# Chunk 0 of a two-layer interaction network: rows picked by TensorE instead of read back from scratch

**Profiler page.** How to read it: one execution, slowest core, us unless ns; L and a number is a source line. 1 busy time by engine, 2 the same in 40 slices (tenths; PEclk the granted TensorE clock), 3 DMA queues, 4 the chain that set the end, 5 groups by cost and what they waited for, 6 DMA issues and landing times.

```text
span 350.6 us, 2989 instructions; the slowest of 8 cores (344.1 to 350.6 us)
## 1 busy us (share of the span) xinstructions
PE 318.8 (91%) x940; PEld 171.0 (49%) x940; DVE 273.9 (78%) x267; ACT 117.8 (34%) x166; POOL 83.7 (24%) x68
## 2 busy tenths in 40 slices
PE   1906675999999999999999999999999999999987
PEld 0402232546455455564554555555454546565746
DVE  1121749999898989898989899898989898979410
ACT  1012111252516161626142424443242425264112
POOL 2736256834424343334150000000000000000000
PEclk9967896999999999999999999999999999999996
DMA  7578776885647484848393829271627341120000
GB/s 184 134 191 216 233 252 224 234 238 176 216 167 219 123 270 128 265 115 274 115 300 90 270 80 287 60 259 65 217 94 229 98 141 31 13 47 2 0 0 0
DMA packets 23379, 54.85 MB, mean 156 GB/s; under 512 B 5475, under 2 KB 11188, under 8 KB 19396
## 3 DMA queue, kind: packets, MB, share of 16 engines
q1 hardware_dynamic: 15284, 42.63, 39.2%
q10 hardware_dynamic: 6032, 10.98, 10.0%
q0 software_dynamic: 2048, 1.05, 2.6%
HBM read 44.16 MB, written 2.10 MB: 132 GB/s over the span
## 4 chain that ended last, share of the span: by engine, by line
PE 41%; DVE 31%; issue 10%; DMA 10%; ACT 3%; SPq 2%; ACTq 1%; DVEq 1%
PE pz L694 25%; DVE P L420 19%; DVE Plo L430 8%; DMA x_scratch<-XG 5%; PE pz L689 4%; DMA xrot<-x_scratch 3%; PE pz L685 3%; PE pz L686 3%; DMA w0x<-in_w0x 2%; DVE h L458 1%; ACT h1f_rows L581 1%; ACT h L580 1%; PE pz L784 1%; ACTq L261 1%; SPq L261 1%
## 5 line engine op out<-in xcount | busy, mean ns | idle before, releaser
L420 DVE TENSOR_TENSOR P<-xrot,hrep 128x1024 f32<-128x1024 f32 x128 | 151.8, 1219 | 0.5 <-DMA hrep<-hT_rows 0.5
L694 PE MATMUL pz<-P,W1f 128*128 128x512 f32 x320 | 147.1, 598 | 1.8 <-DVE P L420 1.8
L387 POOL DMA_INDIRECT XG<-in_table,ids_t x64 | 83.5, 1304 | 100.5 <-DVE P L420 87.8
L545 ACT CAST Phi<-P 128x1024 fp32r<-128x1024 f32 x48 | 50.3, 1047 | 149.8 <-DVE P L420 146.9
L694 PEld LDWEIGHTS pz<-P,W1f 128*128 128x128 f32 x320 | 59.9, 191 | 69.2 <-issue 66.2
L694 PE MATMUL pz<-P,W0f 128*128 128x512 f32 x128 | 66.0, 644 | 12.1 <-DVE P L420 12.1
L430 DVE TENSOR_TENSOR Plo<-P,Phi 128x1024 fp32r<-128x1024 f32 x48 | 58.5, 1219 | 6.7 <-ACT Phi L545 6.7
L420 DVE TENSOR_TENSOR P<-xrot,xrep 128x1024 f32<-128x1024 f32 x32 | 38.9, 1219 | 25.7 <-DMA xrot<-x_scratch 25.7
L685 PE MATMUL pz<-Phi,W1lo 128*128 128x512 f32 x96 | 55.6, 580 | 0.0
L694 PEld LDWEIGHTS pz<-P,W0f 128*128 128x128 f32 x128 | 26.1, 205 | 35.5 <-issue 19.6
L689 PE MATMUL pz<-Plo,W1hi 128*128 128x512 f32 x96 | 31.5, 410 | 7.5 <-DVE Plo L430 7.5
(11 more groups left out here) (62 smaller groups left out, 139.0 us busy)
## 6 DMA issues: line engine op xcount, KB each, us to landing
xrot<-x_scratch SPq DMA_DIRECT2D x30, 1024.0 KB, 6.0
hrep<-hT_rows ACTq DMA_DIRECT2D x32, 256.0 KB
xrep<-x_scratch SPq DMA_DIRECT2D x16, 256.0 KB
x_scratch<-XG SPq DMA_DIRECT2D x58, 32.0 KB
xrot<-x_scratch SPq DMA_DIRECT2D x2, 768.0 KB
W1f<-in_w ACTq DMA_DIRECT2D x1, 1024.0 KB
XG<-in_table,ids_t POOLq DMA_INDIRECT x64
XQ<-x_scratch SPq DMA_DIRECT2D x16, 64.0 KB
```

What stands on the lines that cost most here:

```text
L387: nc.gpsimd.indirect_dma_start(XG[:, q % XG_RING, D * g:D * g + D], None, table, bass.IndirectOffsetOnAxis(ap=idx[:, n:n + 1], axis=0)).th ...
L420: nc.vector.tensor_tensor(P[:, ring % P_RING, :, :], pair, other.unsqueeze(1).broadcast_to([128, 2, T]), ALU.mult).then_inc(made, 1)
L545: nc.scalar.copy(Phi[:, (x.part - 1) % PART_RING, :, :], whole).then_inc(hi_ready, 1)
L694: last = nc.tensor.matmul(acc, full_w[:, t, :], P[:, (x.n - 1) % P_RING, t, :], start=opens and t == 0, stop=closes and t == 1)
```

**Starting point.**

| what | before |
|---|---|
| median of three runs | 351.63 us |
| profiled execution, its time and the span of its slowest core | 352.55 us, 350.6 us |
| spans of the eight cores | 344.1 to 350.6 us |
| TensorE busy in the span; VectorE; ScalarE | 318.8 us; 273.9 us; 117.8 us |
| TensorE busy from 100 to 300 us | 198.21 of 200 us |
| TensorE busy from 17.60 to 44.05 us, granted clock | 12.59 of 26.45 us, 0.74 |
| TensorE busy from 44.05 to 56.10 us, granted clock | 6.33 of 12.05 us, 0.94 |
| transfers, whole span | 54.85 MB, mean 156 GB/s |

**Reference program.**

```python
def _cin(x, Ws, bs):                       # x: B, 32, 32
    h = x
    for i, (W, b) in enumerate(zip(Ws, bs)):
        z = einsum('bhd,bmd,ohm->bod', h, x, W.reshape(O, H, F))
        z = relu(z + b[None, :, None])     # O = 128, 128, 1
        if i < n_layers - 1:
            h, direct = z[:, :O // 2], z[:, O // 2:]
        else:
            direct = z
        directs.append(direct)
    return sum(concatenate(directs, axis=1), axis=-1)
...
e = stack([tbl_0[ids[:, 0]], ..., tbl_31[ids[:, 31]]], axis=1)
h = concatenate([_cin(e, ...), dense_ctx], axis=1)
y = relu(relu(h @ W_top1 + b_top1) @ W_top2 + b_top2) @ W_top3
```

**Patch.** Chunk 0 no longer reads `xrep` and the first half of `xrot` from scratch. A 512 KB input `pick` of zeros and ones is loaded into the last slot of `P`, and TensorE multiplies it with the gathered rows: 24 matmuls of 32 rows by 128 columns make six layouts of the chunk in PSUM, which ScalarE copies out. Chunk 0's `h` is spread by two more matmuls, and layer 1 of chunk 0 reads it from PSUM. The other loads wait until the ids are there, the gathers of chunk 1 wait for the picks, W1 is loaded by SyncE behind the first scratch writes, and W2 by ScalarE behind layer 0 of chunk 0. Ahead of step 0 stands layer 0 of chunk 0 alone; step 0 holds that of chunk 1, step 1 that of chunks 2 and 3, and from step 2 on all is as it was. The warm-up matmuls no longer wait for weights. The cut diff:

```diff
+FIRST_STREAMS = {0: LAYER1[0:6] + [("L0", 0, 0, 1), ("L0", 1, 0, 1)] + LAYER1[6:8],
+                 1: (LAYER1[0:2] + [("L0", 0, 0, 1), ("L0", 1, 0, 1)] + LAYER1[2:6] + [("L0", 0, 0, 2)] + LAYER1[6:8]
+                     + [("L0", 1, 0, 2)])}
...
+FIRST_Z0 = {0: 8, 1: 5}
...
-WARM_UP = 10
+WARM_UP, WARM_KEEP = 9, 1
...
             sp.dma_start(ids_t[:, :], ids).then_inc(idx_loaded, 16)
-            write_scratch(sp, 0, range(REP // 2))
-            for q in range(AHEAD):
-                load_xrep(q)
-                load_early(q)
-                load_across(q)
+            sp.wait_ge(idx_loaded, 16)
+            sp.dma_start(P[:, P_RING - 1, :, :].rearrange("p t n -> p (t n)"), pick_d).then_inc(pick_loaded, 16)
+            write_scratch(sp, 0, range(REP))
+            sp.dma_start(W1f[:, :, :], w1_d).then_inc(w1f_loaded, 16)
             load_late(0)
+            write_scratch(sp, 1, range(REP))
+            load_xrep(1)
+            load_early(1)
+            load_across(1)
             write_scratch(sp, 2, range(REP))
-            load_late(1)
             load_xrep(2)
             load_early(2)
+            load_across(2)
+            load_late(1)
             load_late(2)
...
             def gather(q, g):
+                if q == 1 and g == 0:
+                    pool.wait_ge(pick_done, 3)
...
+                if x.kind == "L1" and x.q == 0:
+                    dve.wait_ge(h_spread, x.half + 1)
+                    other = pV[:, x.half, :]
...
+            act.wait_ge(idx_loaded, 16)
             act.dma_start(hid1[:, :, :].rearrange("p k n -> p (k n)"), w0_d).then_inc(w0_loaded, 16)
...
+            act.wait_ge(pick_done, 1)
+            nc.scalar.copy(copy_of(0), picked(0)).then_inc(copied, 1)
+            act.wait_ge(pick_done, 3)
+            for k in (4, 5):
+                nc.scalar.copy(copy_of(k), picked(k)).then_inc(copied, 1)
+            px_high(0)
+            for k in (1, 2, 3):
+                nc.scalar.copy(copy_of(k), picked(k)).then_inc(copied, 1)
+            act.wait_ge(bias_loaded, 16)
+            z0_out(0)
...
+            pe.wait_ge(warm_zero, 1)
+            keep_warm(WARM_UP)
+            pe.wait_ge(pick_loaded, 16)
+            pe.wait_ge(*gathered(0))
+
+            def pick_one(k, n):
+                rows = slice(F * n, F * n + F)
+                return nc.tensor.matmul(piece(k, n), pick[rows, k, :], XG[rows, 0, :], start=True, stop=True)
+
+            for k in range(QUAD):
+                for n in range(REP):
+                    last = pick_one(k, n)
+            last.then_inc(pick_done, 1)
+            for first in range(2):
+                if first == 1:
+                    pe.wait_ge(pick_first, 2)
+                for n in (first, first + 2):
+                    pick_one(QUAD, n)
+                    pick_one(QUAD + 1, n).then_inc(pick_done if first else pick_first, 1)
             pe.wait_ge(w0_sum, 1)
...
+            for x in STEPS[-1]:
+                main(x)
+            pe.wait_ge(w_lo, 1)
+            x_main(0)
+            keep_warm(WARM_KEEP)
+            pe.wait_ge(copied, PICKS)
+            pe.wait_ge(h_made, 1)
+            for half in range(2):
+                nc.tensor.matmul(pV[:, half, :], pick[0:H, PICKS + half, :], hT, start=True, stop=True).then_inc(h_spread, 1)
```

More of the change, by code:

```diff
@@ L44 @@
 AHEAD = 2
-STREAM = [("L1", 0, 0), ("L1", 0, 1), ("L1", 1, 0), ("L1", 1, 1), ("L0", 0, 0), ("L1", 2, 0), ("L1", 2, 1), ("L0", 1, 0),
-          ("L1", 3, 0), ("L1", 3, 1)]
+PICKED = [None, 0, 1, ROT // 2, 2, 3]
+PICKS = len(PICKED)
+W = GATHERS * D
+LAYER1 = [("L1", u, half, 0) for u in range(ROT_PAIRS) for half in range(2)]
+STREAM = LAYER1[0:4] + [("L0", 0, 0, 2)] + LAYER1[4:6] + [("L0", 1, 0, 2)] + LAYER1[6:8]
+FIRST_STREAMS = {0: LAYER1[0:6] + [("L0", 0, 0, 1), ("L0", 1, 0, 1)] + LAYER1[6:8],
+                 1: (LAYER1[0:2] + [("L0", 0, 0, 1), ("L0", 1, 0, 1)] + LAYER1[2:6] + [("L0", 0, 0, 2)] + LAYER1[6:8]
+                     + [("L0", 1, 0, 2)])}
 def forms_of(entry):
-    kind, u, half = entry
+    kind, u, half, _ = entry
     return "split" if kind == "L1" and half == 1 and u >= 1 else "whole"
@@ L62 @@
 LAST_Z2_BY_ACT, LAST_Z2_BY_DVE = (0, 1), (2, 3)
-AT_X_MAIN = 9
+AT_X_MAIN = {(0, 7): 1, (1, 4): 2, (1, 11): 3, **{(q, 9): q + AHEAD for q in range(2, NQ - AHEAD)}}
+FIRST_Z0 = {0: 8, 1: 5}
 Z2_PRODUCT, Z2_SUM, Z2_OUT = (1, 3), (1, 5), (1, 6)
-WARM_UP = 10
+WARM_UP, WARM_KEEP = 9, 1
+W1_PARTS, W2_PARTS = (0, 1), (0, 7)
 TOP_LOAD_STEP = 2
@@ L90, in __init__ @@
     def __init__(self, entry, step, at):
-        (self.kind, self.u, self.half), maker = entry
-        self.split = maker == "split"
+        self.kind, self.u, self.half, ahead = entry
+        self.split = forms_of(entry) == "split"
         self.step, self.at = step, at
-        self.q = step + AHEAD if self.kind == "L0" else step
+        self.q = step + ahead
 def all_slots():
-    layer0, layer1 = ([k for k in STREAM if k[0] == kind] for kind in ("L0", "L1"))
-    slots = [Slot((e, forms_of(e)), step, i) for step in range(-AHEAD, 0) for i, e in enumerate(layer0)]
+    slots = [Slot(e, -1, u) for u, e in enumerate([("L0", 0, 0, 1), ("L0", 1, 0, 1)])]
     for q in range(NQ):
-        stream = STREAM if q + AHEAD < NQ else layer1
-        slots += [Slot((e, forms_of(e)), q, at) for at, e in enumerate(stream)]
+        stream = FIRST_STREAMS.get(q, STREAM if q + AHEAD < NQ else LAYER1)
+        slots += [Slot(e, q, at) for at, e in enumerate(stream)]
     part = 0
@@ L111 @@
 SLOTS = all_slots()
-STEPS = {q: [x for x in SLOTS if x.step == q] for q in range(-AHEAD, NQ)}
+STEPS = {q: [x for x in SLOTS if x.step == q] for q in range(-1, NQ)}
 PARTS = [x for x in SLOTS if x.split]
@@ L142, in last_chunk, with build @@
     return unit if unit < QUAD else QUAD * (unit - QUAD + 2) - 1
-PX_AT = {(0, 6): 2, (1, 6): 3, **{(QUAD * k - AHEAD, 8): QUAD - 1 + k for k in range(1, NK)}}
-def build(nc, table, ids, dense_ctx, w0_d, w0x_d, w1_d, w2_d, bias_d, ones_d,
+PX_AT = {(0, 6): 1, (1, 2): 2, (1, 9): 3, **{(QUAD * k - AHEAD, 8): QUAD - 1 + k for k in range(1, NK)}}
+def build(nc, table, ids, dense_ctx, w0_d, w0x_d, w1_d, w2_d, bias_d, ones_d, pick_d,
           W_top1, b_top1, W_top2, b_top2, W_top3, out):
@@ L217, in build, with by_blocks, piece, picked @@
         w2 = hid2[:, :, :].rearrange("p k n -> p (k n)").rearrange("p (t n) -> p t n", n=128)
-        pz0, pz1, pV = ps("pz0", [128, 2, T]), ps("pz1", [128, 2, T]), ps("pV", [128, 2, T])
-        pM = ps("pM", [128, 2, T])
+        pick = P[:, P_RING - 1, :, :].rearrange("p t n -> p (t n)").rearrange("p (k n) -> p k n", n=128)
+        pz0, picked_banks = ps("pz0", [128, 2, T]), ps("picked_banks", [128, 6, T])
+        pz1, pV, pM = (picked_banks[:, 2 * n:2 * n + 2, :] for n in range(3))
+        def by_blocks(a):
+            return a.rearrange("p (n c) -> p n c", n=REP)
+        def piece(k, n):
+            if k < QUAD:
+                return picked_banks[:, n, W * k:W * k + W]
+            return picked_banks[:, QUAD + n // 2, 2 * W * (n % 2) + W * (k - QUAD):2 * W * (n % 2) + W * (k - QUAD) + W]
+        second_banks = picked_banks[:, QUAD:6, :].rearrange("p b (n t c) -> p (b n) t c", n=2, c=W)
+        def picked(k):
+            return picked_banks[:, 0:REP, W * k:W * k + W] if k < QUAD else second_banks[:, :, k - QUAD, :]
+        picked_pair = picked_banks[:, 0:REP, W:3 * W].rearrange("p n (t c) -> p t n c", c=W)
+        def copy_of(k):
+            return by_blocks(xrep[:, 0, :] if k == 0 else xrot[:, 0, PICKED[k], :])
         idx_loaded, idx_ready = sem("idx_loaded"), sem("idx_ready")
@@ L225, in build @@
         top_loaded, w1f_loaded = sem("top_loaded"), sem("w1f_loaded")
-        w2f_loaded = sem("w2f_loaded")
+        w2f_loaded, pick_loaded = sem("w2f_loaded"), sem("pick_loaded")
+        pick_done, pick_first, copied = sem("pick_done"), sem("pick_first"), sem("copied")
+        h_spread, warm_zero = sem("h_spread"), sem("warm_zero")
         w0_sum, w_hi, w_low_rows, w_lo, z2m_zero = (sem("w0_sum"), sem("w_hi"), sem("w_low_rows"), sem("w_lo"),
@@ L234, in build @@
         early_loaded = [sem(f"early_loaded{r}") for r in range(X_RING)]
-        across_loaded = [sem(f"across_loaded{q}") for q in range(AHEAD)]
+        across_loaded = {q: sem(f"across_loaded{q}") for q in (1, 2)}
         late_loaded = [sem(f"late_loaded{r}") for r in range(X_RING)]
@@ L265, in turn, with turn_past_first @@
             return 16 * (q // ring + 1)
+        def turn_past_first(q, ring):
+            return 16 * ((q + ring - 1) // ring)
         def z2_of(rows, k):
@@ L314, in load_late @@
                 sp.wait_ge(*written(q))
-                first = ROT // 2 + (q < AHEAD)
+                first = ROT // 2 + (q < X_RING)
                 sp.dma_start(xrot[:, q % X_RING, first:ROT, :].rearrange("p r t -> p (r t)"),
@@ L407, in product @@
                 pair = xrot[:, x.q % X_RING, 2 * x.u:2 * x.u + 2, :]
-                if 2 * x.u < ROT // 2:
```

(100 more changed lines are left out.)

**Outcome.** Slower: a run takes 6.0% more time than it did.

The change made the kernel slower. It takes 372.77 us (median of four runs, 371.02 to 374.60) against 351.65 us of the kernel before (351.15 to 351.74): 1.0601 times as long, 95% interval 1.0566 to 1.0636. In two of the four runs some pairs of cores kept a higher clock than the others; the interval is that of the three runs in which the two halves of the chip agree.

A forecast was written before the change was run, and what follows sets the result against it. TensorE was taken to bound the long middle: first layer-1 matmul at 28.5 us, 300.8 of work behind it, 4 for chunk 1's layer 0, 5 idle, 1 between span and measured time, gave 339 us, range 333 to 346.

The forecast's parts named there:

- the sum itself: Whole kernel: 28.5 + 300.8 + 4 + 5 = 338.3 us, and with 1 us between span and measured time 339.
- the early start: Start of chunk 0, off the scratch: first layer-1 matmul at about 28.5 us instead of 44.05, 15.5 earlier.
- the old work behind it: TensorE after the first layer-1 matmul: about 300.8 us as in the kernel before, without its 5.72 us gap.
- what chunk 1 gives back: Behind the first layer-1 matmul: chunk 1's layer 0, some 4 us, and 5 us idle for its h.
- The idle time for chunk 1's `h`: TensorE before chunk 1's layer 1: two slots, some 3 us, cover a spread that took 9.7 us; 5 us idle.
- The strongest way to be slower: Later gathers starve step 1, chunk 1's spread and chunk 2's scratch trip cost some 10 us more each: 363 us; slower 0.06.

**Why the prediction was wrong.**

The main cause of the slowdown is TensorE's clock. From about 20 us to about 180 us it was granted 0.81 of full speed on 13 of 16 pairs of cores (0 and 1, 2 and 3, and so on) in four runs, and on those cores the span is 367.5 us in the mean, against 351.3 us on the six cores of the same runs that kept the full clock: some 16 us. Behind it stands a second one: even without that clock the change gains nothing, since the lead of its early start is lost again before chunk 2. The forecast was 339 us, 34 us short: the clock is about half of that, the lost lead about the other half.

- **The step that failed was the sum itself: the early start, plus the old work behind it, plus 9 us for what chunk 1 gives back.** It took 300.8 us for the work behind the first layer-1 matmul, from the kernel before, whose clock was 1.00 through the long middle. That work doesn't take the same time in the changed kernel. From chunk 2 to chunk 6, with equal work and no idle TensorE, it took 82.42 us instead of 72.09. Nothing in the forecast allowed for a clock other than the old one, and its range of 333 to 346 us ended 27 us short.
- **What makes the low clock likely.** The change keeps TensorE going with products of zeros from 1.46 us, and then does the picks, layer 0, the spread and layer 1 with waits of under a microsecond. With the zero matmuls taken out, 1 pair of 16 had the low clock and the kernel took 360.0 us. With the zeros left in and TensorE made to stand for 6 us between the picks and layer 0, none of 16 had it, and the kernel took 360.6 us. With a long row of zeros put ahead of layer 0 in the kernel before, 6 of 24 had it, where the plain kernel had 1 of 100. With the picks added to the kernel before as dead work it was none of 40. So the low clock comes much more often when TensorE gets to its first real work at full clock without a pause, and it can come without picks. It is a raised chance: with only the gathers of chunk 1 freed, four cores that started just like that went through layer 1 at 1.00 in the profiled run and didn't get it. What decides it is not shown, nor why the chip does so; the change was not measured again beside these runs.
- **The early start was right, and better than forecast.** Layer 1 was to start at 28.5 us and did at 22.93. The picks had been priced at 0.24 us a record, 11.6 us in all, from full-height matmuls. That took the length of one record for its price: the 24 records of that row are 242 ns long but overlap and fill only 2.9 us, 0.12 us each. The 48 pick records, in four row groups, overlapped more and took 2.46 us.
- **The idle time for chunk 1's `h` was mis-sized.** The forecast had 5 us, although its own figures, two slots of some 3 us against a spread of 9.7, leave 6.7. On the slowest core TensorE stood for 6.38 and 6.62 us there, and for 3.64 before it. The spread went out at 50.98 us and its first product came at 58.57, 7.6 us, near the 9.7 of before; but it went out only 6.0 us after layer 0 of chunk 1 was done, 5.3 of them a wait of ScalarE that the profile can't name, on this core. With that one wait for the spread taken away (layer 1 of chunk 1 multiplied with other data, zero matmuls out) the kernel took 353.8 us instead of 360.0.
- **The strongest way to be slower was named with a cause that is small.** It was that later gathers starve step 1, and then 363 us. With the gathers of chunk 1 freed from their wait for the picks, the matmul behind chunk 1's first product came 1.2 to 3.9 us earlier on cores 0 to 3, and cores at the low clock had a mean span of 364.7 us instead of 367.5: some 3 us, of the 24 that this way was priced at.
- **Without both causes (no zeros, and no wait for chunk 1's `h`) the kernel is as fast as before, not faster:** 353.8 us against 352.5. Layer 1 starts at 25.48 us on its slowest core; by the read of chunk 2's layer 1 that core is at 110.79 us, where the slowest core before was at 111.70. Of its 18.6 us of lead, layer 0 of chunk 1 takes 3.9 (at full clock), and TensorE's idle time of 14.2 us instead of 5.9 takes 8.3; the rest is mostly the clock of 0.5 behind those gaps, which was not run by itself.

What the change would take at full clock on all cores with its own start was not run: both ways to keep the clock start layer 1 later, at 26.81 and 30.43 us instead of 22.93. Its cores that kept the clock had spans of 349.1 to 354.9 us, where the kernel before has 344.1 to 350.6, so no gain there either. The nearest run on record, with only the gathers of chunk 1 freed and no core at the low clock, took 356.4 us.

**What to carry to other kernels.**

A sum that adds old work behind a new start holds only if the clock stays, so look at the granted clock of every core after a change to how an engine starts up, and count cores over several runs, as one profile shows one draw. Keeping TensorE warm ahead of its first real work can cost more than it saves: with 10 zero matmuls taken out this kernel took 12.8 us less. Price an instruction that overlaps by the busy time of its group over the count, and not by the length of one. And an earlier start is worth only what the second piece of work can follow: price the time from chunk 0 to chunk 1 before that of chunk 0.

**What the runs showed of the hardware.**

- A third clock. Under the same kind of load TensorE was granted 1.00 for the whole middle in the kernel before, and 0.81 until about 180 us in the changed one, whereupon it rose to 1.00 although TensorE was as busy as before (20.00 of 20 us on either side). After a gap and a stretch at 0.5 it went back to 0.81 and not to 1.00 while this lasted (on core 1, 0.55 from 48 to 53 us, and 0.81 from 113 to 170).
- It comes by pairs of cores, and by chance: the kernel before had it too, on cores 4 and 5 in one run of 25, and in one run of the change cores 2, 3, 6 and 7 had mean clocks of 0.947 to 0.958 and the other four 0.885 to 0.894.
- The Trainium skill, "TensorE: Matmul & The Clock Gate", section "Seeing it yourself", tells of a limiter that takes a whole die to 13/16 of the clock once three of its cores run dense matmuls, and holds it there while the load lasts. 13/16 is 0.8125, and the level agrees with the 0.81 here. That it takes the whole die, that it lasts with the load, and that dense work on all cores is enough do not agree: pairs of one die went apart, it ended at 180 us under full load, and the kernel before ran dense on eight cores at 1.00 in 99 of 100 pairs. By that rule both kernels would have run at 0.81, and the clock would not have told them apart. The page also says that operands of zeros don't bring it on, and the trace agrees: with the long row of zeros in the kernel before, all eight cores multiplied zeros from 5 to 24 us at 1.00. In the change it came some 7 us after the picks, the first work on other numbers.
- Matmuls of 32 rows in four row groups filled 2.46 us with 48 records, 51 ns each, where 24 records of 128 rows and few columns filled 2.9 us, 121 ns each. The Trainium skill, "TensorEngine Tiling (Array Packing)", section "Key Properties", says that such tiles load weights and multiply in parallel, and the trace agrees.
- Waits of 4 to 7 us that no engine's signal explains: ScalarE on core 1 of the change, whose ReLU started 5.3 us after its input was done (on core 0 it started at once), and TensorE inside the picks on four cores. The profile puts them to another core or an unknown queue; what they are stays open.
